# Twelve products of zeros ahead of the first real ones, and the first loads dealt out differently over two queues

## The edit

TensorE waits until GpSimd has blanked `zeros` and runs twelve products of `zeros` with itself (128x128 each) into a corner of PSUM that is overwritten later, and only then waits for the token weights. The second half of the token weights is issued by ACT and no longer by SP. ACT issues the transfer of `params` only once `dft` and both halves of the token weights have landed; the table load that followed it now stands before that wait.

```diff
@@ constants
+WARM = 12
@@ sync
             sp.dma_start(dft, dft_d).then_inc(tokw_in, 16)
-            for i in range(2):
-                sp.dma_start(tokW[i].rearrange("k i m -> k (i m)"), tok_W[:, TOK * i:TOK * (i + 1)]).then_inc(tokw_in, 16)
+            sp.dma_start(tokW[0].rearrange("k i m -> k (i m)"), tok_W[:, 0:TOK]).then_inc(tokw_in, 16)
             for n in range(3):
                 load_x(n)
@@ scalar
+            act.dma_start(tokW[1].rearrange("k i m -> k (i m)"), tok_W[:, TOK:2 * TOK]).then_inc(tokw_in, 16)
+            act.preload_act_table_set("natural_log_exp_and_others")
+            act.wait_ge(tokw_in, 48)
             act.dma_start(params[:], params_d).then_inc(params_in, 16)
-            act.preload_act_table_set("natural_log_exp_and_others")
             act.wait_ge(weff_ready, 1)
@@ tensor
+            pe.wait_ge(pads_blank, 3)
+            for _ in range(WARM):
+                pe.matmul(ps[:, 0, 0:P], zeros[:, 0:P], zeros[:, 0:P], start=True, stop=True)
             pe.wait_ge(tokw_in, 48)
```

## The computation

```python
xp = jnp.pad(x, ((0, 0), (0, 0), (0, PAD), (0, 0)), mode='edge')       # x: (4, 64, 128, 64)
patches = xp[:, :, idx, :]                                             # 16 long, stride 8
xf = jnp.fft.rfft(patches, axis=-2, norm='ortho')
x_emb = jnp.concatenate([x_real, x_imag], axis=-1) @ W.T               # W: (64, 64 * 9 * 2)
h = x_emb.reshape(B, V * N, -1)
h = h + attn_block(layernorm(h))                                       # mixer with two scans
h = h + ffn_block(layernorm(h))                                        # attention and 8 experts, top 2
```

## Baseline

| | |
|---|---|
| time, median of 3 runs | 433.54 us (433.29 to 436.24) |
| the profiled execution | 434.29 us, its span in the trace 432.6 us |
| PE busy | 375.0 us, 87% of the span |
| DVE busy | 268.5 us, 62% |
| ACT busy | 216.8 us, 50% |
| POOL busy | 123.1 us, 28% |
| mean granted TensorE clock | 0.909 |
| mean DMA rate | 76 GB/s |

### Profiler output for the unedited kernel

The page is one execution under the profiler, slowest core; times in us unless marked ns, Lnnn a source line. Parts: engine busy times, 40 slices in busy tenths (PEclk is TensorE's granted clock), DMA queues, the critical chain, the costliest instruction groups (busy, mean ns, idle before and its releaser), DMA issues. The chain is left out here.

```text
span 432.6 us, 7074 instructions
## 1 busy us (share of the span) xinstructions
PE 375.0 (87%) x2686; PEld 197.1 (46%) x2686; DVE 268.5 (62%) x461; ACT 216.8 (50%) x331; POOL 123.1 (28%) x104
## 2 busy tenths in 40 slices
PE   1999986835868959999999998889989899999996
PEld 1765431201326734554543443344446546555554
DVE  0012483582387847979879868636868677567472
ACT  1014732612772123558777688977475336445340
POOL 1007970000026001122125326421409044053060
PEclk9999986866798555969999999999999899999999
DMA  7960000030005781000000000646605404720101
GB/s 269 436 256 24 2 0 0 0 98 1 1 0 142 187 197 38 0 16 14 14 4 15 1 15 14 137 92 198 192 2 113 100 12 136 208 74 2 26 1 26
DMA packets 15517, 33.09 MB, mean 76 GB/s; under 512 B 7084, under 2 KB 7340, under 8 KB 14972
## 3 DMA queue, kind: packets, MB, share of 16 engines
q1 hardware_dynamic: 11676, 30.76, 24.0%
q10 hardware_dynamic: 3808, 1.87, 1.5%
HBM read 21.35 MB, written 1.18 MB: 52 GB/s over the span
## 5 line engine op out<-in xcount | busy, mean ns | idle before, releaser
L1023 DVE TENSOR_REDUCE small<-ps 128x1 f32<-128x512 f32 (+3 forms) x160 | 91.9, 631 | 24.3 <-PE ps L1355 23.6
L803 ACT ACTIVATE early<-ps 128x1024 f32<-128x1024 f32 (+3 forms) x96 | 74.5, 809 | 42.2 <-PE ps L1374 40.8
L837 ACT ACTIVATE early<-ps 128x512 f32<-128x512 f32 x96 | 56.5, 599 | 62.8 <-PE ps L1430 56.3
L1430 PE MATMUL ps<-QT,KT 64*128 64x512 f32 x384 | 69.7, 408 | 2.7 <-ACT early L837 2.5
L1187 PE MATMUL ps<-work,params 128*128 128x512 f32 (+2 forms) x104 | 50.9, 695 | 16.7 <-DVE work L916 10.3
L1355 PE MATMUL ps<-KT,QT 64*128 64x512 f32 (+3 forms) x192 | 63.8, 468 | 0.2
L1374 PE MATMUL ps<-QT,KT 64*128 64x512 f32 (+3 forms) x192 | 49.4, 415 | 7.0 <-DMA QT<-placing 5.1
L1430 PEld LDWEIGHTS ps<-QT,KT 64*128 64x128 f32 x384 | 37.9, 184 | 27.4 <-issue 17.7
L537 POOL TENSOR_SCALAR_AFFINE_SELECT early<-early 128x512 f32<-128x512 f32 x32 | 20.5, 641 | 103.4 <-ACT early L803 103.4
L1390 PE MATMUL ps<-early 128*32 128x512 f32 (+3 forms) x384 | 43.0, 528 | 0.3 <-ACT work L774 0.3
L1355 PEld LDWEIGHTS ps<-KT,QT 64*128 64x128 f32 x192 | 33.6, 222 | 14.7 <-DVE small L1023 12.8
(11 more groups left out here) (170 smaller groups left out, 556.8 us busy)
## 6 DMA issues: line engine op xcount, KB each, us to landing
early<-routing_weights SPq DMA_DIRECT2D x64, 128.0 KB, 3.1
early<-in_x SPq DMA_DIRECT2D x2, 2304.0 KB, 17.1
early<-in_x SPq DMA_DIRECT2D x2, 2048.0 KB, 12.8
QT<-high SPq DMA_DIRECT2D x16, 128.0 KB, 2.8
QT<-high SPq DMA_DIRECT2D x8, 256.0 KB, 4.7
QT<-low SPq DMA_DIRECT2D x8, 256.0 KB, 5.0
KT<-kparts SPq DMA_DIRECT2D x12, 128.0 KB, 2.8
work<-in_rope SPq DMA_DIRECT2D x2, 512.0 KB, 4.8
```

The costliest lines, as they stand in the source:

```text
L803: act.activation(PT[:, G % 4, 2 * a:2 * a + 2, 0:w], ps[:, bank:bank + 2, 0:w], ACT.Exp, scale=float(HD) ** -0.5).then_inc(probs_ready, 1)
L837: act.activation(silu1[:, n % 4, :], ps[:, n % 3, :], ACT.Silu).then_inc(silu_ready, 1)
L1023: dve.tensor_reduce(dst, src, AX.X, ALU.max).then_inc(maxed, 1)
L1430: return pe.matmul(ps[:, bank, :], w[rows, q, i, :], cut(t[b], c)[rows], start=term == 0, stop=term == 2)
```

## A guess before measuring

One chain bounds the kernel up to 35 us, with the first input piece binding after the change. Patches starting earlier (2.6 us) plus full pace (2.2 us) give about 4.5 to 5 us: 429.0 us, range 426.5 to 433.5.

## Measured

New time over old: 0.993, so faster.

| | before | with the change |
|---|---|---|
| time, median of 20 runs | 434.89 us (428.95 to 438.56) | 430.04 us (427.49 to 434.74) |
| ratio, with its 95% interval | | 0.993 (0.9901 to 0.9958) |
| span of the profiled execution | 432.6 us | 432.5 us |
| PE busy | 375.0 us | 379.6 us |
| mean granted TensorE clock | 0.909 | 0.892 |

The kernel became 0.4 to 1.0% faster: the ratio makes it 3.0 us (0.007 x 434.89), between 1.8 and 4.3. The medians stand 4.85 us apart because they hold all runs, while the ratio leaves out, for each kernel, those more than 1.5% above its fastest. The profiled execution of the changed kernel is one of its slowest (434.21 us), so its span says nothing of the gain. Its start, though, can be read.

What follows compares the result with a forecast made beforehand.

Steps and rivals of the forecast that it cites:

- The weights come some 2 us earlier with the parameters out of the way: Start of the kernel: moving the parameters' 0.9 MB out of the way brings the token weights some 2 us earlier than 9.26.
- The idle products raise the pace in time: TensorE's wait for weights: idle products start at 1.8 us, end near 8; weight products at full pace end near 12.
- The danger that twelve slow ones end at 9.6 us or later: Before the weight products: slow idle products end behind the weights, nothing is won, 434 us; no separate chance given.
- The input then binds: Before the patches: first input piece lands at 14.5 us, bytes ahead about the same; patches start there instead of 17.13 (2.6 us).
- The patches save 2.2 us by running at full pace: First patch products: 40 records took 4.32 us at about half pace; full pace throughout saves 2.2 us.
- The rival in the prediction: Start: idle products don't lift the pace, it falls in thin weight products, or they end late; 434 us, no separate chance.
- The later stages shift with the start, less a little: After the start: a dependent chain shifts with the 4.5 to 5 us, less a little where clock and transfers fall otherwise.

## Review

### Why the prediction was right in its time and where a step missed

The main cause of the measured outcome is that the chain at the start of the kernel, from the loads to the mixer's first product, became 3.67 us shorter (34.94 us to 31.27), and the rest of the kernel, a dependent chain, shifts with it on average: the measured ratio 0.993 is 3.0 us, 1.8 to 4.3. Taking either half of the change away left part of that: with the idle products alone the mixer started 3.18 us earlier, with the loads alone 2.53. The predicted time was 429.0 us, and 430.04 was measured. But the gain was forecast at 4.5 to 5 us, which lies above the measured interval; the time came nearer than the gain because the forecast counted from 433.54 us, a median of 3 runs, and the median of 20 was 434.89.

- **The weights come some 2 us earlier with the parameters out of the way.** Right: 6.88 us instead of 9.26, and between 6.4 and 7.2 us in three further kernels with these loads. With the parameters issued just behind the second half of the weights on the same queue, without the wait, the weights were there by 7.16 us as well, so the order is enough for this part.
- **The idle products raise the pace in time.** Right: they began at 1.87 us, ended at 6.20 and hid in the wait; the 32 records of the weight products took 3.79 us instead of 7.09. They were forecast to end near 8, behind the weights; they ended before them. The danger that twelve slow ones end at 9.6 us or later wasn't there: where they ran slow they took 5.49 us and ended near 7.4. With the idle products alone and the old loads, the weight products took 4.46 us. They were forecast to end near 12 us and ended at 10.7, which gained nothing, as the input came later.
- **The input then binds.** Right: the patches' wait now ends with the first input piece. But its landing time was mis-sized. The prediction said that the bytes ahead of it stay about the same, so 14.5 us; the wait for it ended at 12.79. Part of the parameters' 0.9 MB no longer goes ahead of it: issued without the wait for the weights, the parameters put it back to 14.50 us. Over all seven traces it landed between 12.5 and 12.9 us with the parameters held back, and between 13.9 and 14.5 without. The Trainium skill's page "DMA: Bandwidth & Descriptors", section "Queues, rings and completion order", says that a DMA engine takes turns between the queues it has work for; that agrees, as a transfer on ACT's queue held up one on SP's by 1.7 us.
- **The patches save 2.2 us by running at full pace.** Here the prediction failed. Their first 40 records took 4.21 us at a granted clock of 0.50, nearly the 4.32 us of before, and the first piece's products as a whole took 9.97 us instead of 9.32, a loss of 0.65 where 2.2 of gain were in the sum. The pace, raised by the idle products, was lost again, and the runs lay it to the thin weight products: with the idle products alone the clock fell at 11.4 us in the midst of them; with dense products behind them it fell the same (10.9 us); with a product of zeros between each two of them it stayed at 1.00, and the first piece's products took 7.20 us, the 2.1 us less than before that the prediction had counted on (one execution of each). The rival in the prediction named this fall, but as something that, with idle products ending too late, would take the whole gain, at 434 us. It took only the share of the patches.
- **The two misses partly cancelled.** The input 1.7 us earlier than thought and the patches 2.9 us worse than thought (0.65 lost where 2.2 were to be gained) make 3.7 us at the mixer, where 4.5 to 5 were forecast. That the sum came this near is partly luck. The range proves little of the steps: with the loads alone the kernel took 430.80 us, with the idle products alone 432.44, and with the input landing at 14.50 again 430.37, all inside 426.5 to 433.5.
- **The later stages shift with the start, less a little.** On average this agrees (3.0 us, with an interval that holds 3.67), but single traces scatter widely: in the profiled execution of the changed kernel the lead was 2.5 us at the first masked scores and zero at the experts' first products, after 80 us at a granted clock of 0.91 where the kernel before had 1.00. In the traces of the other five kernels with all or part of the change, the experts' first products came 3.9 to 6.6 us earlier than in the kernel before, where the mixer's had come 2.5 to 4.9 us earlier. The mean granted clock differs between executions of one kernel too (0.884 to 0.907 over the 20 of the changed one) and their times by 7 us, so one execution can't show a gain of 3.

The Trainium skill's page "TensorE: Matmul & The Clock Gate", section "HAM oscillation — how this bites in real kernels", tells of a clock that falls in waits for transfers. By that rule alone, products behind the weight products would have kept the clock up here; the trace of the kernel that had them disagrees, as the clock fell at 10.9 us with TensorE busy without a gap from 1.87 us on.

### What to carry to other kernels

Free products in a wait at the start of this kernel were worth what the stage behind them gained by the faster pace, and only that stage: 3.3 us of a 7.1 us stage. Look at how densely the first real products fill TensorE: here the clock fell again during or just behind thin ones, before the dense stage began; products of zeros between them kept it up, where the same kind of product behind them did not, in one traced execution each. And when two parts of a change feed the same chain, find the next thing that binds (here the first input piece) before adding the gains: 3.18 and 2.53 us alone made 3.67 together.

### What the runs showed of the hardware that was not expected

- The granted clock in the records reads 1.00 at the start of all seven traces, while the pace of the products is that of the lower level: 32 records in 7.09 us cold and 3.79 us warm, both at 1.00. The Trainium skill's page "TensorE: Matmul & The Clock Gate", section "Seeing it yourself", advises not to trust the recorded clock events fully; this agrees.
- The clock fell during gapless work (near 10.9 us, busy since 1.87), and stayed up through an idle stretch of 0.78 us that followed denser work.
- Gapless thin products didn't raise the pace either: in the kernel before, 32 records ran from 9.26 us on for 7.09 us at 222 ns each, and the first 40 records of the patches behind them still took 108 ns each.
- The pace of the twelve idle products changed between executions of the same opening: 24 records took 4.33 us in one, 4.56 in another and 5.49 in three others, as the pace rose sooner or later.
- Landing times differ between executions of the same loads: the weights landed at 6.41, 6.86, 7.16 and 7.19 us in four kernels with the same issues, and at 8.47 and 9.26 us in two with the old ones.
